# One ring of nine tiles for the scan's operands, multiplied in place, with the sums one step earlier

### Which function is being tuned?

```python
def _forward(x, W_in, conv_w, conv_b, W_x, W_dt, b_dt, A_log, D, W_out):
    ...
    def step(h, inp):
        u_t, d_t, B_t, C_t = inp
        dA = jnp.exp(d_t[..., None] * A)
        h = dA * h + (d_t * u_t)[..., None] * B_t[:, None, :]
        y_t = jnp.einsum('bdn,bn->bd', h, C_t)
        return (h, y_t)
    ...
    y = ys.transpose(1, 2, 0) + D[None, :, None] * x_conv
    y = y * jax.nn.silu(z_gate.transpose(0, 2, 1))
    out = jnp.einsum('bdl,cd->bcl', y, W_out)
    return out.reshape(Bb, C, Hh, Ww)
...
x = x + _L2_conv_ref(_gn(x), ...)
x = x + _L3_conv_ref(_gn(x), L3_conv_filt_w)
```

### What does the change do?

The three `du` tiles and six `hs` tiles become one ring of nine, indexed by the running number of the tile over both images. The DMA loads `du` into the tile, `inflow` multiplies it in place, and the state times C is written there as well. A load is now issued four steps ahead and waits for the `ysum` that frees its tile; `inflow` waits only for its load (and B). All inflows run on GpSimd; before, tiles 1 and 10 of the first image and 7 of the second ran on VectorE. `ysum` stands four steps behind in place of five, and the skip term and the gating, which follow it, move one step earlier. The products by C that GpSimd takes are those of tiles 4, 13, 19 and 4, 9, 19 in place of 4, 14, 19 and 5, 9, 21.

```diff
-YLAG = 5
+YLAG = 4
...
-POOL_IN = [tuple(q for q in range(NSCAN) if q not in (1, 10)), tuple(q for q in range(NSCAN) if q not in (7,))]
-POOL_HC = [(4, 14, 19), (5, 9, 21)]
+POOL_HC = [(4, 13, 19), (4, 9, 19)]
...
 CONV_OPENS = {7: (0, 0), 8: (0, 1), 10: (1, 0), 11: (1, 1)}
-DU_AT = (4, 16)
+DU_AT = (3, 15)
...
-AHEAD = 2
+AHEAD = 4
+
+RING = 9
...
-        du = [late.take([128, L]) for i in range(3)]
-        hs = [late.take([128, L]) for i in range(6)]
+        hs = [late.take([128, L]) for i in range(RING)]
...
-        s_du = [Signal(sem(f"du{i}_loaded"), 16 * NSCAN // 3) for i in range(3)]
+        s_du = [sem(f"du{i}_loaded") for i in range(RING)]
...
-        s_dbu = [Signal(sem("dbu_done_dve")), Signal(sem("dbu_done_pool"))]
+        s_dbu = Signal(sem("dbu_done"), NSCAN)
...
-        def inflow(eng, engine, b, par, q, k):
-
+        def tile(img, q):
+
+            return hs[(img * NSCAN + q) % RING]
+
+        def inflow(eng, engine, b, par, q):
+
+            turn, slot = divmod(b * NSCAN + q, RING)
             wait(eng, s_bc, b, s_bc.per)
-            wait(eng, s_du[q % 3], b, 16 * (q // 3 + 1))
-            wait(eng, s_y, b, q // 3 - 1)
-            engine.tensor_tensor(hs[q % 6][:], du[q % 3][:], bst[par][:], ALU.mult).then_inc(s_dbu[k].sem, 1)
+            eng.wait_ge(s_du[slot], 16 * (turn + 1))
+            engine.tensor_tensor(tile(b, q)[:], tile(b, q)[:], bst[par][:], ALU.mult).then_inc(s_dbu.sem, 1)
 
         def state(img, q):
 
-            return hs[q % 6] if q in POOL_HC[img] else pd[q % 2]
+            return tile(img, q) if q in POOL_HC[img] else pd[q % 2]
...
-            engine.tensor_tensor(hs[q % 6][:], state(img, q)[:], cst[par][:], ALU.mult).then_inc(s_hc[k].sem, 1)
+            engine.tensor_tensor(tile(img, q)[:], state(img, q)[:], cst[par][:], ALU.mult).then_inc(s_hc[k].sem, 1)
...
@@ -1402,26 +1406,26 @@
                 c, g = SCAN[n]
                 if n in (0, NSCAN // 2):
                     wait(sp, s_duw, b, 16 * (c + 1))
-                if n >= 3:
-                    shared(sp, s_dbu, POOL_IN, b, n - 3)
-                elif b:
-                    shared(sp, s_dbu, POOL_IN, b - 1, NSCAN + n - 3)
+                nth = b * NSCAN + n
+                if nth >= RING:
+
+                    sp.wait_ge(s_y.sem, (nth - RING) // 3 + 1)
                 src = bass.AP(D["du"].tensor, ((par * 2 + c) * DC + g * GD) * L, [[0, NS], [L, GD], [1, L]])
-                sp.dma_start(du[n % 3][:], src).then_inc(s_du[n % 3].sem, 16)
...
                 for q in range(NSCAN):
+                    if scan and q == 5:
+                        write_du(b, par, 1)
                     if scan and q + AHEAD < NSCAN:
                         load_du(b, par, q + AHEAD)
-                    if front and q + AHEAD >= NSCAN:
-                        load_du(b + 1, 1 - par, q + AHEAD - NSCAN)
-                    if scan and q == 5:
-                        write_du(b, par, 1)
                     if scan and q == 7:
                         stack(b, 1, 0)
                         stack(b, 1, 1)
                     if front:
+                        for n in ((0,), (1, 2, 3))[q - 22] if q >= 22 else ():
+                            load_du(b + 1, 1 - par, n)
...
-                        mm = nc.tensor.matmul(py[p, half(h)], env["ysel"][:, g % 4, :], hs[(3 * r + i) % 6][:, half(h)],
+                        mm = nc.tensor.matmul(py[p, half(h)], env["ysel"][:, g % 4, :], tile(b, 3 * r + i)[:, half(h)],
...
-                        if q in POOL_IN[b]:
-                            inflow(p, nc.gpsimd, b, par, q, 1)
+                        inflow(p, nc.gpsimd, b, par, q)
                         if q - 2 in POOL_HC[b]:
                             times_c(p, nc.gpsimd, b, par, q - 2, 1)
...
-                    shared(v, s_dbu, POOL_IN, img, q)
+                    wait(v, s_dbu, img, q + 1)
                     wait(v, s_da, img, q + 1)
-                    nc.vector.tensor_tensor_scan(state(img, q)[:], pd[q % 2][:], hs[q % 6][:], 0.0, ALU.mult, ALU.add).then_inc(s_h.sem, 1)
+                    nc.vector.tensor_tensor_scan(state(img, q)[:], pd[q % 2][:], tile(img, q)[:], 0.0, ALU.mult, ALU.add).then_inc(s_h.sem, 1)
...
                         scan_tile(b, q - 1)
-                    if scan and q not in POOL_IN[b]:
-                        inflow(v, nc.vector, b, par, q, 0)
...
-                        if q == 3:
+                        if q == 2:
                             gated(d, 1, uf[1], gate1[1 - par])
...
-                        if q == 15:
+                        if q == 14:
                             wait_read(v, use, "gate1", 1)
                             gated(b, 0, u[par][0], gate0)
```

More of the change, by code:

```diff
@@ L1404, in load_du @@
                     wait(sp, s_duw, b, 16 * (c + 1))
-                if n >= 3:
-                    shared(sp, s_dbu, POOL_IN, b, n - 3)
-                elif b:
-                    shared(sp, s_dbu, POOL_IN, b - 1, NSCAN + n - 3)
+                nth = b * NSCAN + n
+                if nth >= RING:
+                    sp.wait_ge(s_y.sem, (nth - RING) // 3 + 1)
                 src = bass.AP(D["du"].tensor, ((par * 2 + c) * DC + g * GD) * L, [[0, NS], [L, GD], [1, L]])
-                sp.dma_start(du[n % 3][:], src).then_inc(s_du[n % 3].sem, 16)
+                sp.dma_start(tile(b, n)[:], src).then_inc(s_du[nth % RING], 16)
             def turn(b, use, front=False, scan=False, tail=False):
```

### What did one profiled run look like?

One profiled execution on the slowest core, in us unless ns is written; L12 is line 12 of the kernel. 1 busy time (PEld: TensorE's weight loads), 2 busy tenths in 40 slices (PEclk: granted clock), 3 DMA queues, 4 the chain that ended last, 5 costly groups with the idle time before them and its releaser, 6 DMA issues.

```text
span 538.6 us, 4551 instructions; the slowest of 8 cores (530.8 to 538.6 us)
## 1 busy us (share of the span) xinstructions
PE 405.4 (75%) x1530; PEld 190.3 (35%) x1530; DVE 398.2 (74%) x444; ACT 220.1 (41%) x287; POOL 168.2 (31%) x104
## 2 busy tenths in 40 slices
PE   1419999788896898874888784668555797988867
PEld 1117532233592533722223221112112443435423
DVE  3775767978625415369977779979799999955995
ACT  3433889655100427456624665256542221301000
POOL 0460000000000000052524434453235667880651
PEclk9755999989556598966778866556855898999888
DMA  3760152100000003483364575473355874002400
GB/s 77 159 147 1 26 122 71 36 1 0 1 0 1 1 0 89 116 208 76 107 175 112 130 166 143 93 195 87 104 132 125 222 184 118 0 0 70 134 0 29
DMA packets 17311, 46.59 MB, mean 87 GB/s; under 512 B 4987, under 2 KB 6809, under 8 KB 17165
## 3 DMA queue, kind: packets, MB, share of 16 engines
q1 hardware_dynamic: 17289, 46.31, 35.1%
HBM read 30.51 MB, written 2.62 MB: 62 GB/s over the span
## 4 chain that ended last, share of the span: by engine, by line
PE 26%; DVE 23%; issue 7%; DMA 4%; POOL 3%; ACT 3%; SPq 1%; POOLq 0%; DVEq 0%; ACTq 0%
DVE delta_rows L1814 9%; PE spare L1505 5%; DVE late L1297 4%; PE ysum L1494 4%; DMA late<-du_scratch 3%; PE spare L1593 3%; PE ysum L1593 2%; DVE late L1349 2%; POOL late L1333 2%; PE delta_rows L1609 2%; PE ysum L1484 2%; PE spare L1533 1%; PE spare L1538 1%; DVE late L1814 1%; PE delta_rows L153 1%
## 5 line engine op out<-in xcount | busy, mean ns | idle before, releaser
L1333 POOL TENSOR_TENSOR late<-late,early 128x1024 f32<-128x1024 f32 x45 | 94.2, 2106 | 173.4 <-PE ysum L1494 76.9
L1814 DVE TENSOR_TENSOR_SCAN delta_rows<-delta_rows,late 128x1024 f32<-128x1024 f32 x42 | 96.1, 2288 | 26.4 <-POOL late L1333 15.2
L1703 ACT ACTIVATE delta_rows<-delta_rows,w_nega 128x1024 f32<-128x1024 f32 x48 | 52.2, 1087 | 105.7 <-PE delta_rows L1609 105.6
L1609 PE MATMUL delta_rows<-dstk,w_sel 96*128 96x512 f32 x96 | 48.0, 590 | 46.8 <-DVE late L1349 39.2
L1349 DVE TENSOR_TENSOR late<-delta_rows,early 128x1024 f32<-128x1024 f32 x42 | 51.3, 1221 | 1.2
L1297 POOL TENSOR_TENSOR late<-late 128x768 f32<-128x768 f32 x25 | 42.4, 1713 | 26.3 <-DVE late L1922 14.4
L1609 PEld LDWEIGHTS delta_rows<-dstk,w_sel 96*128 96x128 f32 x96 | 19.4, 238 | 80.7 <-DVE late L1349 43.4
L1494 PE MATMUL ysum<-late,w_ysel 128*32 128x512 f32 x192 | 45.6, 850 | 0.0
L1297 DVE TENSOR_TENSOR late<-late 128x768 f32<-128x768 f32 x25 | 39.9, 1617 | 0.0
L1593 PE MATMUL spare<-late,w_eye 128*128 128x384 f32 x100 | 36.9, 513 | 3.9 <-POOL late L1297 3.0
L1505 PE MATMUL spare<-early,w_wconv 96*96 96x512 f32 x64 | 34.0, 681 | 5.7 <-ACT early L1741 3.3
(11 more groups left out here) (235 smaller groups left out, 672.8 us busy)
## 6 DMA issues: line engine op xcount, KB each, us to landing
late<-du_scratch SPq DMA_DIRECT2D x48, 512.0 KB, 5.5
dstk<-early SPq DMA_DIRECT2D x16, 192.0 KB, 3.9
early<-late SPq DMA_DIRECT2D x21, 128.0 KB, 2.4
late<-late SPq DMA_DIRECT2D x4, 567.0 KB
early<-bc_scratch SPq DMA_DIRECT2D x4, 512.0 KB, 6.3
late<-late SPq DMA_DIRECT2D x4, 504.0 KB, 5.4
du_scratch<-early SPq DMA_DIRECT2D x4, 384.0 KB, 3.3
late<-late SPq DMA_DIRECT2D x2, 697.5 KB, 6.9
```

What stands on the lines that cost most here:

```text
L1333: engine.tensor_tensor(hs[q % 6][:], du[q % 3][:], bst[par][:], ALU.mult).then_inc(s_dbu[k].sem, 1)
L1609: mm = nc.tensor.matmul(pd[q % 2][:, half(h)], sel, dstk[j][:, half(h)], start=True, stop=True)
L1703: nc.scalar.activation(pd[q % 2][:], pd[q % 2][:], ACT.Exp, scale=env["nega"][:, c * NG + g:c * NG + g + 1]).then_inc(s_da.sem, 1)
L1814: nc.vector.tensor_tensor_scan(state(img, q)[:], pd[q % 2][:], hs[q % 6][:], 0.0, ALU.mult, ALU.add).then_inc(s_h.sem, 1)
```

### How fast was the old version?

| | before |
|---|---|
| time, median of 3 runs (lowest to highest) | 541.57 us (541.08 to 541.66) |
| the profiled execution, its own time | 540.7 us |
| its span, slowest core | 538.6 us |
| spans of cores 0 to 3 / 4 to 7 (median) | 532.5 / 538.5 us |
| granted TensorE clock, median of cores 0 to 3 / 4 to 7 | 0.829 / 0.791 |
| TensorE matmul busy | 405.4 us (75%) |
| VectorE busy | 398.2 us (74%) |
| ScalarE busy | 220.1 us (41%) |
| GpSimd busy | 168.2 us (31%) |

### What was predicted before the run?

VectorE was taken to set the scan's pace. Gains of 5.1 (inflows), 5 (exponentials) and 3 us (output projection), less 2 us of loss, gave 11 us: 530.5 us, range 524.5 to 538.

### Did it help?

New time over old: 0.9737, so faster.

| | before | after |
|---|---|---|
| time, median | 541.62 us | 526.82 us |
| lowest to highest | 541.08 to 541.79 | 526.71 to 528.73 |
| span of the slowest core, profiled | 538.6 us | 525.0 us |
| VectorE busy, whole span | 398.2 us | 396.5 us |
| GpSimd busy, whole span | 168.2 us | 181.9 us |

The kernel became faster: ratio 0.9737, 95% interval 0.9714 to 0.976, that is 14.8 us between the medians. The profiled execution of the kernel before was a slow one, in which cores 4 to 7 had the lower granted clock, so the figures that matter are also given for its cores 0 to 3.

What follows compares the result with a forecast made beforehand.

Steps and rivals of the forecast that it cites:

- the wait for the exponentials: In the scan, VectorE waits 9.6 us for ScalarE's exponentials; with the sums a step earlier, about 5 us come back.
- four convolution matmuls: In one TensorE step of the scan, said to take 3.6 us beside a 3.6 us round of sums, making exponentials late.
- the wait for the output projection: At 380 us VectorE waits 5.2 us behind skip term and sums; moved a step forward, about 3 us return.
- the work that left VectorE: In the scan, three inflows of 1.2, 1.2 and 2.7 us go from VectorE to GpSimd: 5.1 us gained.
- products stretched by GpSimd: GpSimd's added and moved products can overlap and stretch VectorE's SBUF products in the scan; 2 us of loss allowed.
- the first tile of each image: VectorE's 15.3 us of waits for GpSimd's inflow stand there; the load hangs on delta, so nothing is gained.
- The feared slower first load: Each image's first load slowed by load bursts; part of the slower case, 12 us lost against 10, 543.5 us; slower 0.07.
- untied inflows matter little: Outside each image's first tile, freed inflows matter little, as VectorE waited for GpSimd only those two times; no size given.

### Why was the prediction right, and which terms were mis-sized?

The prediction said 530.5 us with 524.5 to 538 as its range; 526.82 us was measured. The direction was right, and so was the mechanism: the change is worth the idle time and the work that it takes from VectorE in the scan. The sizes of its terms were off in both directions, so that the sum came nearer than its terms did is partly luck.

- **The main cause is the order of TensorE's work.** With the order alone (the sums four steps behind, skip term and gating with them, and three of GpSimd's products by C moved by one or two tiles) the kernel took 530.2 us, 11 us less than the kernel before in the same rounds (541.2 us). With ring and inflows but the old order it took 541.8 us, as before. Before, a round of sums shared a step with eight convolution instructions, so that the next spread of delta came 8.5 us after the last; in the new order it came after 3.9 us. In the mean of the eight cores the order alone took VectorE's idle time in the scan from 23.5 to 10.3 us, and 10.0 of these 13.2 us are the wait for the exponentials made from that spread (10.9 to 0.9 us; on cores 0 to 3 alone 10.6 to 0.8). The prediction wrote of four convolution matmuls in that step; its row shows eight instructions in the same 3.6 us.
- **Mis-sized: the wait for the exponentials.** The prediction took about 5 of its 9.6 us as coming back. It fell to 1.7 us, so 7.9 came back; in the mean of the eight cores it fell from 10.9 to 1.7 us, by 9.2. Nearly all the steps in which sums or the skip term met other products were relieved, not only the worst.
- **Mis-sized: the wait for the output projection.** 3 us were foretold and 2.2 measured on the profiled cores (5.2 to 3.0), 1.8 in the mean of the eight (4.8 to 3.0). The first half of the projection still stands behind a round of sums (3.6 us at 354 us), and VectorE waits for it for 1.8 us.
- **Mis-sized: the work that left VectorE.** The prediction counted 5.1 us for the three inflows less 2 us for products stretched by GpSimd. On the profiled cores VectorE's busy time in the scan fell by 3.0 us, as foretold, but these figures flattered it: the one inflow of 2.7 us was itself stretched, and on three of the eight cores none was (at most 1.23 us). In the mean of the eight cores the inflows were 4.4 us, the busy time fell by 1.3, and about 3 us were given back, chiefly in the products of the step sizes, which rose from 12.0 to 15.7 us. With the three inflows put back on VectorE in the changed kernel it took 528.0 us, 1.1 us more. Moved alone in the kernel before, they had gained 0.5% (about 3 us), and moved next to the order without the ring about as much (530.2 to 527.0 us).
- **Right: the first tile of each image.** VectorE waited 15.3 us for GpSimd's inflow before and 14.7 us after, nearly all at the first tiles. The feared slower first load did not come: the first loads of the two images took 8.0 and 7.3 us from issue to landing before, and 7.1 and 6.7 us after. The later loads of a burst became slow, up to 18.7 us, and the median of all rose from 5.5 to 8.0 us, as these two lines of the page show, for the kernel before and after:

```profile
late<-du_scratch SPq DMA_DIRECT2D x48, 512.0 KB, 5.5
```

```profile
late<-du_scratch SPq DMA_DIRECT2D x48, 512.0 KB, 8.0
```

GpSimd waited for such loads, but behind the first tile of each image VectorE waited for an inflow only twice, for 0.5 and 0.4 us.

- **Right in the time: untied inflows matter little.** In the scan GpSimd waited for, before:

```profile
POOL late L1333 <- PE ysum L1494: 79.6, 12, 14.8
POOL late L1333 <- DMA late<-du_scratch: 79.3, 8, 56.6
```

and after:

```profile
POOL late L1337 <- DMA late<-du_scratch: 87.3, 14, 55.7
POOL late L1353 <- DVE late L1817: 45.6, 6, 9.6
```

The inflows no longer wait for the sums themselves. They wait for their loads, and these now wait for the sums that free the tile (42.4 us on the queue that issues them), so the tie has moved and is not gone; GpSimd's products by C, which are reached earlier, wait 45.6 us for the scan in place of 5.3. Nearly all these waits were off the path (behind the first tiles VectorE waited 1.9 us for inflows with order and inflows alone and 0.4 us in the changed kernel, in the mean of the cores): without the ring, with order and inflows alone, the kernel took 526.99 us, and the changed kernel beside it 526.99 us. The ring of nine, the multiplication in place and the loads four ahead are worth nothing in time there, in two parts that cancel: the first image's scan is 1.9 us shorter with the ring and the second's 2.7 us longer, mostly by VectorE's busy time. (With the order alone it was 530.2 us and with order and ring 528.0, a difference inside the intervals.) In the old order the ring cost about 4 us (537.4 us with the inflows alone, 541.8 us with the ring as well): VectorE's products of the step sizes came beside GpSimd's and rose from 12.0 to 15.4 us. With the new order those products are stretched already without the ring (15.4 us with the order alone), so the ring adds no such loss.

The terms as measured, for the mean core: the waits for the exponentials gave 9.2 us where 5 were foretold, the output projection 1.8 for 3, and VectorE's work 1.3 for 3.1 net. Waits for GpSimd's inflow gave 0.9 us, and with some smaller ones 12.4 us less idle and 1.3 us less busy make 13.7 us of scan. The times differ by 14.8 us. The remaining 1 us lies outside the scan, where the cores differ among themselves, and was not traced to a cause. How much each of the four moved pieces of the order (sums, skip term, gating, GpSimd's products by C) is worth by itself was not tried either; that the sums and the skip term matter most is read from what VectorE no longer waits for. TensorE's granted clock in the scan rose from 0.75 to 0.79 in the mean of the cores; on cores with an equal clock, 0.77 to 0.78, the scan still went from 240.0 and 240.4 us to 226.6 and 227.0.

### What carries over to other kernels?

Where an engine that sets the pace waits briefly and often for another, look at what stands in the same step of the in-order engine two links upstream: moving a block of work by one step (with the pieces that follow it) so that two large blocks no longer meet was worth 11 us here. Taking away GpSimd's waits for the sums, 77.4 us with the inflows moved alone and 21.2 us with order and inflows, saved no time, as VectorE hardly waited for the inflows behind them and other waits of GpSimd took their place. Take a change of several parts apart before keeping it all: here two small parts, the order and the three inflows, give the whole gain. Where a part comes out at nothing, look at its stages, since a gain in one may hide a loss in another. And when work is moved to GpSimd or starts earlier there, count VectorE's products with two SBUF inputs that it will meet, over all cores, since one core's trace can show a stretched instance that the others do not have.

### What did the runs show of the hardware that was not expected?

That a wait could protect another engine. With the inflows moved alone, GpSimd stood waiting for the sums for 15.24 us while VectorE multiplied two SBUF tiles twice, in 1.20 and 1.22 us. With the ring GpSimd's product came at that moment, and the two took turns. In the changed kernel (VectorE and GpSimd, core 6):

```profile
257.67 1.20 DVE L1854 TENSOR_TENSOR early<-early 96x1024 f32<-96x1024 f32 x1
257.83 2.90 POOL L1353 TENSOR_TENSOR late<-late,early 128x1024 f32<-128x1024 f32 x1 [9.60 <-DVE late L1817]
258.90 2.90 DVE L1859 TENSOR_TENSOR early<-early 96x1024 f32<-96x1024 f32 x1
```

GpSimd's product, 2.00 us when alone, took 2.90; VectorE's next, 1.22 us when alone, took 2.90. The extra 0.9 us is about what was left of VectorE's first product, and the extra 1.7 us about what was left of GpSimd's. VectorE's products with one operand in PSUM are not touched (min/median/max ns):

```profile
L1353 DVE TENSOR_TENSOR late<-delta_rows,early x42: 1206/1224/1226, 235.3 to 462.3; 128x1024 f32<-128x1024 f32 x42
```

All 42 lie between 1206 and 1226 ns, although GpSimd was at work during 28 of them. The Trainium skill, page "SBUF — State Buffer", section "SBUF: two separate sides", describes this: VectorE and GpSimd share one port pair as an exclusive lock, held for the whole instruction, and VectorE needs it, among others, for operations with two SBUF inputs while GpSimd reads SBUF. The trace agrees, by the 2.90 us beside the untouched 1.22.
